# Node stages of a four-layer graph network: tiles in groups of 7, each layer's end, norm and next projection in one pass, biases added away from TensorE

### Which function is being tuned?

```python
x = _layernorm(x + _L0_gnn_ref(x, src, dst, W, b))            # concat(H, segment_max(H[dst], src)) @ W.T + b
x = _layernorm(x + _L1_gnn_ref(x, edge_index, edge_weight, ...))  # two attention layers, 4 heads
x = _layernorm(x + _L2_gnn_ref(x, edge_attr_128, edge_index, ...))
x = _layernorm(x + _L3_gnn_ref(x, W, b, Wres, bres, edge_weight, src, dst))

def _L2_gnn_ref(...):
    h = _layer_norm(x, ln_gamma, ln_beta)
    s = edge_embeddings + h[center] + h[neighbor]
    theta_edge = silu(silu(s) @ W1 + b1) @ W2 + b2
    agg = segment_sum(h[neighbor] * theta_edge, center)
    return silu(h + agg) @ Wt + bt

def _L3_gnn_ref(...):
    h = x @ W + b
    a = relu(segment_sum(edge_val[:, None] * h[edge_col], edge_row))
    return a + (a @ Wres + bres)
```

### Which lines change?

Node stages: `build_norm` is gone. One `build_nodes` per layer end works on groups of 7 tiles (14 groups, loops written out in full): one DMA, one PSUM copy and one addition per group, norm statistics and factors per group, and the norm, its store and the next layer's product in the same pass a few groups behind. The biases are tiles of 128 equal rows: POOL adds them (with the group's residual in place), DVE adds the bias of the last projection. In the MLP edge stage DVE adds the second bias to the PSUM tile before it multiplies; PE's bias product goes.

```diff
 def build_mlp_edges(nc, T, X):
...
                 def message(i, g):
                     dve.wait_ge(theta_ready, i * 4 + (g + 1))
+                    wait_again(dve, msg_ready, i * 4 + g)
+                    nc.vector.tensor_tensor(theta_b[:, :, :], ps_f[:, :].rearrange("p (j f) -> p j f", f=D),
+                                            repeat(T.b2[:, :], U), ALU.add).then_inc(biased, 1)
+                    dve.wait_ge(biased, i * 4 + (g + 1))
                     wait_again(dve, summed, i * 4 + g)
-                    nc.vector.tensor_tensor(msg[:, :, :], rows[g][:, :, :],
-                                            ps_f[:, :].rearrange("p (j f) -> p j f", f=D), ALU.mult).then_inc(msg_ready, 1)
+                    nc.vector.tensor_tensor(msg[:, :, :], rows[g][:, :, :], theta_b[:, :, :], ALU.mult).then_inc(msg_ready, 1)
...
                 def theta(i, g):
                     pe.wait_ge(act_hid, 2 * (i * 4 + g) + 2)
-                    wait_again(pe, msg_ready, i * 4 + g)
-
-                    nc.tensor.matmul(ps_f[:, :], T.ones_b[0:3, :], T.b2_parts[0:3, :], start=True, stop=False,
-                                     skip_group_check=True)
+                    wait_again(pe, biased, i * 4 + g)
...
-W = 14
-NTURN = NT // W
+G = 7
+NG = NT // G
...
 def build_nodes(nc, T, X, kind):
...
+                def pre_sum(g):
...
+                    nc.gpsimd.tensor_tensor(pre[g % 2][:, :, :], acc[:, at(g), 0:D], nodes[:, at(g), :], ALU.add).then_inc(raw_ready, 1)
+                def add_bias(g):
...
+                    nc.gpsimd.tensor_tensor(x, x, repeat(bias[:, :], G), ALU.add).then_inc(biased, 1)
+                def join(g):
...
+                    nc.gpsimd.tensor_tensor(x, x, v[g % 2][:, :, :], ALU.add).then_inc(joined, 1)
...
+                def add_up(g):
...
+                    nc.vector.tensor_tensor(nodes[:, at(g), :], xr[g % NX][:, :, :], other, ALU.add).then_inc(summed, 1)
+                def measure(g, frm, seen, m, a, d, out):
+                    for j in range(G):
+                        ins = nc.vector.bn_stats(T.stats[:, (g * G + j) * 6:(g * G + j + 1) * 6], frm[:, j, :])
...
+                def normalise(g, frm, to, m, d, s, ready):
+                    link(nc.vector.reciprocal(d[:, :], s[:, :]))
+                    for j in range(G):
+                        ins = nc.vector.tensor_scalar(to[:, j, :], frm[:, j, :], m[:, j:j + 1], d[:, j:j + 1], ALU.subtract, ALU.mult)
...
+                for it in range(NG + 5):
...
+                        if within(g):
+                            add_up(g)
+                        if within(g - 1):
+                            second(g - 1)
+                        if within(g):
+                            first(g)
+                    if kind == "end":
+                        if within(it - 2):
+                            final(it - 2)
+                        if within(it - 1):
+                            again(it - 1)
+                    if kind == "mlp" and within(it - 4):
+                        give(it - 4)
...
+                def copy(g):
...
+                    nc.scalar.copy(flat(vt[g % len(vt)][:, :, :]), pa[g % len(pa)][:, 0:G * P]).then_inc(copied, 1)
+                def root(g, d, s, out, ready):
...
+                    nc.scalar.activation(s[g % 2][:, :], d[g % 2][:, :], ACT.Sqrt, bias=eps[:, :]).then_inc(ready, 1)
...
+                for it in range(NG + 5):
+                    if weight is not None and within(it - 1):
+                        multiply(it - 1)
+                    if kind == "mid" and within(it - 1):
+                        multiply_rows(it - 1)
+                    if kind == "sage" and within(it):
+                        turn_x(it)
+                    if kind in ("mid", "mlp", "gcn") and within(it):
+                        turn(it)
+                    if kind in ("sage", "mlp") and within(it - 4):
+                        multiply_rows(it - 4)
+                    if kind == "sage" and within(it):
+                        turn(it)
+                    if kind in ("sage", "mlp") and within(it - 3):
+                        turn_n(it - 3)
...
-def build_norm(nc, T, X, kind):
...
                 build_nodes(nc, T, X, "sage")
-                build_norm(nc, T, X, "x1")
             build_gat(nc, T, X, "ga")
-            build_nodes(nc, T, X, "gat_mid")
+            build_nodes(nc, T, X, "mid")
             build_gat(nc, T, X, "gb")
...
-        build_nodes(nc, T, X, "gat_end")
-        build_norm(nc, T, X, "x2")
-        build_norm(nc, T, X, "h2")
+        build_nodes(nc, T, X, "end")
         build_mlp_edges(nc, T, X)
         build_nodes(nc, T, X, "mlp")
-        build_norm(nc, T, X, "x3")
         build_gcn_edges(nc, T, X)
         build_nodes(nc, T, X, "gcn")
-        build_norm(nc, T, X, "out")
```

More of the change, by code:

```diff
@@ L1655, in _ @@
                         link(nc.vector.tensor_copy(to, dots[:, :]))
[L1657 to L1667, removed]
                 dve.wait_ge(turned, 1)
@@ L1680, in build_nodes @@
 def build_nodes(nc, T, X, kind):
[L1686 to L1690, removed]
+    resid = {"sage": X.xpad, "mid": None, "end": X.x1, "mlp": X.x2, "gcn": X.x3}[kind]
+    bias = {"sage": T.b0, "mid": T.bg1, "end": T.bg2, "mlp": T.bt, "gcn": T.bres}[kind]
@@ L1704, in build_nodes, with pb @@
[L1704 to L1711, removed]
+        def pb(n, banks):
+            return ctx.enter_context(nc.psum_tensor(f"n{kind}_{n}", [P, banks * 512], F32))
@@ new lines, in build_nodes @@
+        xr = [sb(f"xr{k}", [P, G, D]) for k in range(NX) if resid is not None]
+        pre = [sb(f"pre{k}", [P, G, D]) for k in range(2) if kind == "mlp"]
+        v = [sb(f"v{k}", [P, G, D]) for k in range(2) if kind in ("mid", "end", "mlp", "gcn")]
+        vb = [sb(f"vb{k}", [P, G, D]) for k in range(2) if kind == "mid"]
+        vt_x = [sb(f"vt_x{k}", [P, G, P]) for k in range(1) if kind == "sage"]
+        vt = [sb(f"vt{k}", [P, G, P]) for k in range(1 if kind == "sage" else 2) if kind != "end"]
@@ new lines, in build_nodes, with small @@
+        nt = [sb(f"nt{k}", [P, G, P]) for k in range(1) if kind in ("sage", "mlp")]
+        hb = [sb(f"hb{k}", [P, G, WCAT if by_head else D]) for k in range(2) if weight2 is not None]
+        ob = [sb(f"ob{k}", [P, G, D]) for k in range(2) if kind == "end"]
+        n2 = [sb(f"n2{k}", [P, G, D]) for k in range(2) if kind == "end"]
+        rs = sb("rs", [P, NT * HEADS]) if gat else None
+        eps = sb("eps", [P, 1])
+        def small(n):
+            return [sb(f"{n}{k}", [P, G]) for k in range(2)]
@@ new lines, in build_nodes @@
+        mean, apart, dev, std = small("mean"), small("apart"), small("dev"), small("std")
+        mean2, apart2, dev2, std2 = (small("mean2"), small("apart2"), small("dev2"), small("std2")) if kind == "end" else [None] * 4
+        TWO = kind in ("mid", "gcn")
+        pa = [pb(f"pa{k}", 2) for k in range(2 if TWO else 1)] if kind != "end" else []
+        py = [pb(f"py{k}", 2) for k in range(2 if kind == "gcn" else 1)] if weight is not None else []
+        pn = pb("pn", 2) if kind == "mlp" else None
@@ L1715, in _, with load @@
             def _(sp):
[L1716 to L1727, removed]
+                def load(g):
+                    if g >= NX:
+                        sp.wait_ge(summed, g - NX + 1)
+                    sp.dma_start(xr[g % NX][:, :, :], dram(resid, g)).then_inc(resid_in[g % NX], 16)
@@ new lines, in save @@
+                def save(g):
+                    sp.wait_ge(normed, g + 1)
+                    frm = ob[g % 2] if kind == "end" else nodes[:, at(g), :]
+                    if kind == "gcn" and g == NG - 1:
+                        a = g * G * P
+                        sp.dma_start(X.out[a:N - LAST, :].rearrange("(g p) f -> p g f", p=P), frm[:, 0:G - 1, :])\
+                            .then_inc(stored[g % 2], 16)
+                        sp.dma_start(X.out[N - LAST:N, :], frm[0:LAST, G - 1, :]).then_inc(stored[g % 2], 16)
+                    else:
+                        sp.dma_start(dram(store, g), frm[:, :, :]).then_inc(stored[g % 2], 16)
@@ new lines, in send @@
+                def send(g):
+                    if kind == "end":
+                        sp.wait_ge(done, g + 1)
+                        sp.dma_start(dram(store2, g), nodes[:, at(g), :]).then_inc(sent[g % 2], 16)
+                    else:
+                        sp.wait_ge(rows_ready, g + 1)
+                        sp.dma_start(dram(store2, g), hb[g % 2][:, :, 0:WROW if by_head else D]).then_inc(sent[g % 2], 16)
+                for it in range(NG + 5):
+                    if resid is not None and it < NG:
+                        load(it)
+                    if normal and 0 <= it - 3 < NG:
+                        save(it - 3)
+                    if store2 is not None and 0 <= it - 5 < NG:
+                        send(it - 5)
@@ new lines, in _, with mid_bias, gamma_beta, take_ar @@
+                for k in range(2):
+                    if normal:
```

(191 more changed lines are left out.)

343 lines of the change are left out of this document (100 added, 243 removed).

### What does the profiler show before the change?

The page is one execution under the profiler, slowest core; times in us unless marked ns, Lnnn a source line. Parts: engine busy times, 40 slices in busy tenths (PEclk is TensorE's granted clock), DMA queues, the critical chain, the costliest instruction groups (busy, mean ns, idle before and its releaser), DMA issues. The chain is left out here.

```text
span 17932.6 us, 314108 instructions
## 1 busy us (share of the span) xinstructions
PE 12364.1 (69%) x64407; PEld 9464.3 (53%) x64408; DVE 11582.9 (65%) x35101; ACT 3617.5 (20%) x9806; POOL 11282.6 (63%) x11462
## 2 busy tenths in 40 slices
PE   4777777777656665755556555551999999866666
PEld 2455555555545554545454444441777777533334
DVE  7877777787756665466666666667555555444445
ACT  0011111111101111122222222220444444100000
POOL 0277777777667776177774777760555555177773
PEclk9855555555577776555555555555999999555555
DMA  6133335000073334222223222232333334122223
GB/s 278 31 101 101 101 101 38 2 2 2 6 82 77 77 77 73 56 55 54 54 54 48 53 54 54 54 48 56 80 80 81 81 81 75 52 52 52 52 52 50
DMA packets 1366855, 1154.82 MB, mean 64 GB/s; under 512 B 565166, under 2 KB 1194101, under 8 KB 1352744
## 3 DMA queue, kind: packets, MB, share of 16 engines
q0 software_dynamic: 366272, 661.64, 16.9%
q1 hardware_dynamic: 918187, 469.85, 10.2%
q10 hardware_dynamic: 82016, 19.87, 1.0%
HBM read 870.94 MB, written 285.88 MB: 65 GB/s over the span
## 5 line engine op out<-in xcount | busy, mean ns | idle before, releaser
L1352 POOL DMA_INDIRECT ml_rows<-s_h2row,ml_idx x1664 | 1582.0, 951 | 1560.9 <-DVE ml_idx L1371 1163.4
L512 POOL DMA_INDIRECT s_rec_src<-pls_rec,pls_slot x1563 | 1583.8, 1013 | 1237.3 <-DVE pls_slot L568 770.5
L976 POOL DMA_INDIRECT ga_rows<-s_hrow,ga_idx x1664 | 1667.6, 1002 | 906.1 <-issue 471.0
L1549 POOL DMA_INDIRECT gc_rows<-s_h3row,gc_idx x1664 | 1576.6, 947 | 896.1 <-issue 445.2
L976 POOL DMA_INDIRECT gb_rows<-s_hrow,gb_idx x1664 | 1681.9, 1011 | 683.3 <-issue 472.0
L790 POOL DMA_INDIRECT mx_rows<-s_xpad,mx_idx x1664 | 1618.4, 973 | 604.5 <-issue 442.7
L512 POOL DMA_INDIRECT s_rec_dst<-pld_rec,pld_slot x1563 | 1568.7, 1004 | 496.4 <-issue 365.6
L1595 PE MATMUL gc_ps<-gc_rows,gc_hot 128*128 128x128 f32 x3328 | 1263.8, 497 | 862.6 <-DMA gc_rows<-s_h3row,gc_idx 448.5
L1595 PEld LDWEIGHTS gc_ps<-gc_rows,gc_hot 128*128 128x128 f32 x3328 | 831.0, 311 | 1295.4 <-DMA gc_rows<-s_h3row,gc_idx 865.5
L622 PE MATMUL pls_ps_at<-pls_table,pls_lo_hot_t 128*128 128x98 f32 x3126 | 1039.4, 449 | 460.1 <-ACT pls_table L530 459.3
L622 PE MATMUL pld_ps_at<-pld_table,pld_lo_hot_t 128*128 128x98 f32 x3126 | 1024.0, 443 | 470.0 <-ACT pld_table L530 468.7
(11 more groups left out here) (434 smaller groups left out, 30062.2 us busy)
## 6 DMA issues: line engine op xcount, KB each, us to landing
s_rec_src<-hist_zeros SPq DMA_DIRECT2D x104, 1056.0 KB, 25.1
ml_attr<-s_rec_src SPq DMA_DIRECT2D x416, 256.0 KB, 2.8
pls_rec<-in_edge_attr_dram SPq DMA_DIRECT2D x390, 256.0 KB
mx_reset<-s_reset_src SPq DMA_DIRECT2D x416, 128.0 KB, 3.0
mx_rows<-s_xpad,mx_idx POOLq DMA_INDIRECT x1664, 2.5
ga_rows<-s_hrow,ga_idx POOLq DMA_INDIRECT x1664, 2.6
gb_rows<-s_hrow,gb_idx POOLq DMA_INDIRECT x1664, 2.6
ml_rows<-s_h2row,ml_idx POOLq DMA_INDIRECT x1664, 2.5
```

What stands on the lines that cost most here:

```text
L512: pool.indirect_dma_start(target[:, :], bass.IndirectOffsetOnAxis(ap=slot[g][:, j:j + 1], axis=0), rec[g][:, j, :], None).then_inc(T.moves ...
L976: pool.indirect_dma_start(rows[s][:, j * HEADS:(j + 1) * HEADS, :].rearrange("p h c -> p (h c)"), None, X.hrow[:, :], bass.IndirectOffsetO ...
L1352: pool.indirect_dma_start(rows[g][:, j, :], None, X.h2row[:, :], bass.IndirectOffsetOnAxis(ap=idx[g][:, j:j + 1], axis=0))\
L1549: pool.indirect_dma_start(rows[g][:, j, :], None, X.h3row[:, :], bass.IndirectOffsetOnAxis(ap=idx[g][:, j:j + 1], axis=0))\
```

### What were the times without the change?

| | us |
|---|---|
| time, median of 3 (17924.58 to 17935.0) | 17927.2 |
| the profiled execution: time / span | 17934.58 / 17932.6 |
| busy over the span: PE / DVE / POOL / ACT | 12364.1 / 11582.9 / 11282.6 / 3617.5 |
| layer 0 end: first product to last statistics, then the norm's last DVE start | 7192.0 to 7417.1, 7502.8 |
| between the attention passes: first and last product | 9756.6 to 9856.0 |
| layer 1 end: first and last sum of the tile; then two norms until | 12120.0 to 12249.9; 12471 |
| MLP edge stage: first and last second product | 12508.0 to 15214.3 |
| layer 2 end: first and last product; then the norm's last DVE start | 15222.2 to 15391.4, 15557.6 |
| layer 3 end: first and last product; then the norm's last DVE start | 17693.7 to 17864.2, 17922.8 |

### Did it help?

Faster: a run takes 3.5% less time than it did.

The changed kernel takes 17311.8 us (median of 4, 17305.6 to 17317.4) against 17931.1 us, a ratio of 0.9654 (95% interval 0.964 to 0.9669). Between the two profiled executions the span goes from 17932.6 to 17315.5 us, 617.1 us less. To see where, both traces are cut at each edge stage's first gather and at the start of its last product (attention and GCN stages) or of VectorE's last sum or message (max and MLP stages); what lies between is a layer's end, with the start and close of its stages.

| stretch | before | after | difference |
|---|---|---|---|
| layer 0 end | 372.6 | 288.5 | -84.1 |
| between the attention passes | 115.0 | 103.1 | -11.9 |
| layer 1 end | 380.8 | 247.8 | -133.0 |
| MLP edges | 2721.3 | 2577.8 | -143.5 |
| layer 2 end | 366.8 | 172.7 | -194.1 |

A forecast was written before the change was run, and what follows sets the result against it. Stages follow one another, so their savings add: PE bounds MLP edges and layer 2's end, DVE layer 1's end. 17,927 - 108 (MLP edges) - 514 (node stages) = 17,305 us; predicted 17,300, between 17,180 and 17,430.

The forecast's parts named there:

- MLP edges, forecast -108: MLP edge stage: PE busy for all 2400 us at full clock; dropping the bias product saves 108 us over 416 units.
- 0.26 us of each unit goes: MLP edges: estimated saving per unit without the bias product, which starts 0.31 us ahead of the next product; 416 times.
- the wait for ScalarE that was deducted from it: MLP edges: without the bias product, the next product's loads still wait for ScalarE's last activation, so 0.26 of 0.31 us goes.
- Layer 2's end, forecast -155: Layer 2's end: about 340 us, of which bias products are some 155; 185 us remain with filling.
- the rest of TensorE's work would run at half clock and bound the stage: Layer 2's end: PE-bound at half clock; PE's work besides bias products is about 9.4 us a group, 185 us with filling.
- 9.4 us a group: Layer 2's end: PE's work apart from bias products, per group of 7 tiles; with filling, 185 us.
- Layer 0's end, forecast -77: Layer 0's end: from about 312 to 235 us, keeping six products a tile.
- Layer 1's end, forecast -162: Layer 1's end: DVE-bound, from about 357 to 195 us through wide instructions, one pass and two operations moved to POOL.
- About 12 us a group: Layer 1's end: time left per group after wide instructions, one pass and two operations moved to POOL; 195 us in all.
- Layer 3's end and the stage between the attention passes, forecast -110 and -10: Layer 3's end: about 240 to 130 us, 7 us a group and filling; middle stage: about 100 to near 90.
- The other edge stages were taken as unchanged: Max, attention and GCN edge stages: the forecast sum has no term for them, only 108 and 514 us saved elsewhere.
- The way to the other side: MLP stage: small PE gaps bring half clock, its 2,700 us nearly double, kernel about 20,000 us; slower given 0.03.

### Why was the prediction right, and where its terms were not?

The main cause of the 619 us is work taken off TensorE and VectorE in stages that they bounded, and the clock that came back with it; three parts carry it. The bias products of the layers' ends: with these alone left out of the kernel before, it took 301 us less (17650.1 us). The bias product of the MLP edges: with it alone put back into the changed kernel, that took 17455.0 us, 143 more. The rest, some 226 us, is the layers' ends in groups and one pass: 133 in layer 1's, 73 in layer 3's, 52 in layer 2's, 10 between the attention passes, and 43 lost in layer 0's. From the sum of these parts by stages, about 674 us, 57 go back in the other edge stages. The first and the last part depend on the order in which they are taken: with one-row products put back into the changed kernel, its additions kept, it took 17707.7 us, 396 more, 377 of it in the three ends. Measured that way, groups and one pass give only 4 us of layer 2's end and 47 of layer 3's.

The prediction said 17,300 us and the kernel took 17311.8, but not because each term was right: two savings were put too low, one too high, and one cost was not foreseen. They nearly cancelled.

- MLP edges, forecast -108, measured -143.5. The mechanism held: TensorE bounds the stage at the full clock (busy 2400 of 2400 us, granted clock 1.00, before and after), and VectorE's extra addition, 287.6 us in all, lay in idle time. The size of the step "0.26 us of each unit goes" was off: 0.345 went (143.5 / 416). The gap between the starts of the bias product and of the next product was 0.31 us; the wait for ScalarE that was deducted from it was not there (0.8 us of idle TensorE before these products in the whole stage), and a little more than the gap went.
- Layer 2's end, forecast -155, measured -194. The step that failed is that the rest of TensorE's work would run at half clock and bound the stage. The clock rose to 0.78 on average, TensorE was busy for 89 us of the stage, 6.4 a group, and VectorE became the bound, busy 127 of 145 us. The "9.4 us a group" of other TensorE work does not come out of the trace before either: its two passes kept TensorE busy for 169 and 160 us, and without 155 for the bias products about 12 us a group are left at half clock. One-row products put back in front of each product, with nothing else changed, brought the clock down to 0.50 with TensorE busy for 100 of 100 us of a stretch within it, and that stage to 362.4 us, against 366.8 before the change.
- Layer 0's end, forecast -77, measured -84, for a reason that the prediction did not have. With the bias products alone left out of the kernel before, the stage took 245.9 us; in groups, 288.5. So the products gave 127 us and the new form took 43 back. Half of the 43 is the addition on GpSimd: with it issued by VectorE instead the stage took 267.0 us, and cut to one column 266.8. VectorE's normalising instructions took 510 ns beside it and 341 without:
```profile
L1883 DVE TENSOR_SCALAR nodes_a<-nodes_a,nsage_mean,nsage_dev 128x128 f32<-128x128 f32 x98 | 43.4, 510 | 0.5
```
  For the other half the trace suggests a chain: ScalarE runs its square root, which waits for VectorE's statistics (77 us of waits), ahead of the PSUM copy that TensorE waits for (68 us). The waits are read from the trace; that they are the cause is not shown, as no run had another order.
- Layer 1's end, forecast -162, measured -133. "About 12 us a group" was 14.6 (the weighing starts 190.3 us apart over 13 groups). VectorE stalled behind GpSimd: seven-column instructions took 986 and 821 ns on average and came back to 170 once GpSimd's operations were cut to one column; the stage was then 189.4 us, 58 less, 53 of it because VectorE's instructions became shorter. What did go is mostly work: five operations of single tiles that left VectorE here (bias, gamma, beta, and two copies back into the table) had been busy for 130 us:
```profile
L1949 DVE TENSOR_TENSOR mh_mul<-mh_raw,gamma 128x128 f32<-128x128 f32 x98 | 28.6, 292 | 3.4
L1751 DVE TENSOR_TENSOR ngat_end_v<-ngat_end_pre,bg 128x128 f32<-128x128 f32 x98 | 28.6, 292 | 9.3 <-DVE ngat_end_pre L1745 0.3
...
L1951 DVE TENSOR_TENSOR mh_ob<-mh_mul,beta 128x128 f32<-128x128 f32 x98 | 28.5, 291 | 3.3
...
L1961 DVE TENSOR_SCALAR nodes_b<-mx_ob 128x128 f32 (+1 forms) x98 | 22.2, 227 | 3.5
L1961 DVE TENSOR_SCALAR nodes_b<-mh_ob 128x128 f32 (+1 forms) x98 | 22.2, 226 | 3.3
```
  The width of the instructions is a small part: with VectorE's and ScalarE's wide ones each split into seven, the stage took 13 us more and the kernel 65. Nor was GpSimd the gain: with its operations moved to VectorE the kernel took 17259.1 us and this stage 233.5.
- Layer 3's end and the stage between the attention passes, forecast -110 and -10, measured -107 and -12: the totals held. In layer 3's end some 38 us of stalls behind GpSimd are in the result, and 37 in layer 2's; the forecast had not counted them.
- The other edge stages were taken as unchanged and took 57 us more: 10 in the max stage, 27 in the first attention pass, 20 in the GCN stage, nothing in the second attention pass. GpSimd's indirect gathers account for it: their busy time rose by 9.7, 27.2 and 20.6 us in the three longer stages and by 0.3 us in the second attention pass. The gathers of the first attention pass, before and after (busy us, mean ns):
```profile
L976 POOL DMA_INDIRECT ga_rows<-s_hrow,ga_idx x1664 | 1667.6, 1002 | 906.1 <-issue 471.0
```
```profile
L976 POOL DMA_INDIRECT ga_rows<-s_hrow,ga_idx x1664 | 1694.8, 1018 | 516.7 <-issue 465.6
```
  In all eight profiled kernels this pass took 567 to 569 us more than the sum of its gathers. It took 2242 to 2263 us in the six built on the changed kernel, against 2236 and 2239 in the two built on the kernel before, wide GpSimd work or not; with GpSimd's operations moved to VectorE it took 2242 us instead of 2263. Why the same instruction takes longer in one build than in another stays open. Its median is no guide to the sum: in the second attention pass it rose from 945 to 958 ns with the busy time and the stage unchanged.
- The way to the other side, gaps that bring the MLP stage to half clock, did not come: TensorE stayed busy throughout, since it found its next product ready. In the ends of layers 0, 2 and 3 the opposite happened: gaps came and the clock was higher than before.

### What carries over to other kernels?

A bias as a product of a row of ones is cheap only where TensorE has time to spare: here it cost 127 us of layer 0's end for 77.6 us of its own, as the clock stood at half with it. Before work is moved to GpSimd, look at what VectorE does meanwhile; an operation of 1.09 us on VectorE cost the kernel no more than one of 2.08 us on GpSimd that stalls VectorE meanwhile. And a total that comes out right says little: cut both traces at the same instructions and check each term.

### What did the runs show of the hardware?

TensorE's granted clock is not told by its busy time. Before, in layer 0's end, it was busy for 225.7 of 228 us at 0.50, half of 2.4 GHz; with the one-row products gone it was busy for 85.8 of 108 us at 0.97; with them added to the grouped kernel it was at 0.50 in layer 2's end, busy for 100 of 100 us. Yet in the first pass of layer 3's end of the kernel before, without the products, it stayed at 0.50 (busy 81 of 130 us), while in groups it was at 0.66 (62 of 128). And a three-row bf16 product in each unit of the MLP edges before left the clock at 1.00. No run put a product of 128 rows in the place of a one-row one, so that what about these products holds the clock down is not shown. The Trainium skill, TensorE: Matmul & The Clock Gate, section "What's actually happening", says that a monitor sets the clock by how busy the engine has been recently. By that rule layer 0's end of the kernel before would have run at full clock; the measurement decides, and busy time as the profile counts it is not the measure.

VectorE waits while GpSimd runs a wide operation on SBUF. VectorE's tensor_tensor and tensor_scalar over seven columns lasted 1.93 and 1.99 us beside GpSimd additions of 2.09 and 2.06 us, and 0.17 us alone. The instructions that normalise a tile in layer 3's end:
```profile
L1883 DVE TENSOR_SCALAR nodes_b<-nodes_b,ngcn_mean,ngcn_dev 128x128 f32<-128x128 f32 x98 | 53.8, 620 | 0.5
```
With GpSimd cut to one column they took 343 ns. VectorE's bn_stats, which reads one tile, was not held: 276 ns on average with and without the wide additions. The Trainium skill, SBUF — State Buffer, section "Who interferes with whom", says that a VectorE instruction with two SBUF inputs contends with a GpSimd instruction that reads SBUF, and that one in a mode that uses both port pairs and a GpSimd instruction block each other for the whole instruction. The trace agrees for VectorE's side, held until the end of GpSimd's instruction; which mode its tensor_scalar ran in the trace does not show.
